# Groups of 64 rows with split fp16 products, tanh scores, and two half blocks of rows by ScalarE and GpSimd

## The chip, the cores and the metric

The kernel runs on one core of one Trainium2 chip. The metric is the device time of one execution in microseconds (us), as the median of several runs. TensorE is called PE in the profile, VectorE DVE, ScalarE ACT, GpSimd POOL and SyncE SP. Loads of TensorE's weights stand as PEld.

## What is computed

4096 tokens of 256 features (64 batches of 64) go through two blocks. The first is a mixture of experts with a shared part, chosen per batch. The second is a gated feed-forward layer with LayerNorm for every token, and for a list of tokens a second mixture of eight small experts. Cut to what matters for the second block:

```python
x1 = einsum('btd,hd->bth', x, sw1) + sb1          # h = 128
x2 = einsum('btd,hd->bth', x, sw2) + sb2
sh = ln(silu(x1) * x2)
shared_out = einsum('bth,dh->btd', sh, sw3) + sb3
x_moe = x[index_b, index_t]                       # 512 index pairs
shared_scores = sigmoid(x_moe @ sg_w.T + sg_b)
expert_scores = sigmoid(x_moe @ eg_w.T + eg_b)    # 8 experts
top1 = argmax(expert_scores + exp_bias)
weights = softmax(concat([shared_scores, top1_score]))
h1, h2 = x_moe @ ew1[e].T + eb1[e], x_moe @ ew2[e].T + eb2[e]   # for each expert e
out_e = ln(silu(h1) * h2) @ ew3[e].T + eb3[e]
final = shared_out.at[index_b, index_t].set(shared_out * weights[0] + out_top1 * weights[1])
```

The index pairs are `flat // 512` and `flat % 512` for `flat` = 0, 2, ..., 1022. Only the pairs with a second index under 64 name a token; these are 32 in batch 0 and 32 in batch 1, 64 in all. Writes to the others are dropped. The result is x plus the second block of the first block of x.

## The kernel before, in words

**First block, to about 466 us.** Chunks of 256 columns (tokens) pass TensorE one after the other: a hidden layer (line 1293, 48 matmuls) and, one chunk later, an output layer (line 1327, 48 matmuls). ScalarE applies gelu (1141), copies the result to fp16 (1148) and adds a bias to the output (1236); VectorE makes the fp16 rest (`splits`, 1529) and adds the outputs to the sum (1816); GpSimd gathers the next chunk's columns (2005 to 2012). Sixteen chunks use shared weights; between the fourteenth of them and the last two stand the experts' chunks, some 26, driven by a table that is computed on the chip. In the third to the tenth of these (`extra_step`, 1888) VectorE also adds a constant to 512 rows of x (`add_const`, 1880), which SP loads into one of two stage buffers and stores again (`stage2_loads`, 493). Later chunks sort the index list: `index`, `compare`, `placed` (1767), the packing matmuls `pack` (1424) and `listed` (1789).

**Second block, from 466 us: `stage2_*`.** Each engine has its list written out by hand. The 4096 tokens are eight blocks `k` of 512. Per block: `c_high` (ACT, 556) and `c_low` (DVE, 810) split the sum into two fp16 halves; `first` (PE, 673, 12 matmuls); `silu` (ACT, 562); `gated` (DVE, 817); `g_high` (ACT, 576) and `g_low` (DVE, 822); `centre` (PE, 686, 8 matmuls); `square` (ACT, 568, for the variance); `second` (PE, 699, 12 matmuls into four half banks); `rows` (DVE, 837), four operations that scale a half bank by the inverse root and add the token's own row; then two stores by SP (545). The inverse roots of the first four blocks are GpSimd's (`roots`, 1019), those of the last four ScalarE's and VectorE's (`root`, `late_roots`).

**The group, laid between blocks 6 and 7 and after them.** The listed tokens are worked in groups of 128 (`P`). The first group runs inside the block loop, further ones behind it only if the list is longer. Its steps: gather 128 columns, 96 by GpSimd (1005) and 32 by ScalarE (622); `router` (PE, 707); `gfirst` (716), first products of nine experts (the shared one and eight) in fp32, in sets of 1, 2, 2, 2, 2; `gsilu` (ACT, 582); `ggated` (DVE, 867); `score` (ACT, 588, sigmoid); `choose` (DVE, 874 to 882); `mix` (ACT, 592); `turn_hot` (PE, 723) and `take_hot` (DVE, 886); `weights` (DVE, 891 to 895); `gcentre` (PE, 732; ACT, 598 and 601); `pick` (PE, 744); `gvariance` (PE, 738, 9 matmuls of one column); `gsecond` (PE, 755, nine matmuls of 256 columns); `groots_in`, `groots` (DVE, 899 and 905 to 907) with `groot` (ACT, 611) between; `mixed` (DVE, 916 to 931); and `scatter` (POOL, 1042), which waits until all rows are stored. fp32 matmuls show as two records each.

TensorE's order from block 6 on: `first(6)`, `router`, `gfirst` sets 0 and 1, `centre(5)`, `second(2)`, `gfirst` sets 2 and 3, `first(7)`, `centre(6)`, `second(3)`, `gfirst` set 4, `turn_hot`, `centre(7)`, `second(5)`, `second(4)`, `gcentre`, `pick`, `second(6)`, `second(7)`, `gvariance`, `gsecond`. `second(k)` for 2, 3 and 4 waits for `rows(k - 1)`, those of 6 and 7 for `rows(4)` and `rows(5)`.

Of the kernel before, what the change touches and what calls it, by code (L numbers as in the profile page):

```python
# [104 lines left out]
MGX = MG + 1  # L105
MX = MGX * P
# [12 lines left out]
def program(nc, a):  # L119
    with ExitStack() as ctx:  # L120
# [35 lines left out]
        gam = sb("gam", [P, 2])  # L156
        bet = sb("bet", [P, 2])
        gid = sb("gid", [P, MGX], I32)
        sid = sb("sid", [P, MGX], I32)
        f4 = sb("f4", [P, 16, MG])  # L160
        kint = sb("kint", [P, 2, MG], I32)
        gams = sb("gams", [P, 2])
# [20 lines left out]
        f5 = prep[:, 1920:1920 + 3 * MGX].rearrange("p (n g) -> p n g", g=MGX)  # L183
# [92 lines left out]
        xc_in = [sem(f"xc_in{q}") for q in range(2)]  # L276
        xc_out = [sem(f"xc_out{q}") for q in range(2)]
# [53 lines left out]
        NPIECE = 4 * E + 1  # L331

# [48 lines left out]
        GC = NJ * P  # L381
# [6 lines left out]
        cgT = take(SW, 9216, [DB, P])  # L388
        w3s = take(SW, 9472, [D])
        fwr = take(SW, 9728, [NJ * 2 * DB * P])  # L390
# [6 lines left out]
        moe, moe2, xg = yw[:, 0:D], yw[:, D:2 * D], yw[:, 2 * D:3 * D]  # L397
# [5 lines left out]
        rb = stf[:, 668:677]  # L403
        eb = stf[:, 680:688]
        io8 = stf[:, 690:698]
        fb2s = stf[:, 700:701]
        rlg = stf[:, 712:721]
        rsg = stf[:, 724:733]
        rsel = stf[:, 736:744]
        rcand = stf[:, 748:756]  # L410
        roh = stf[:, 760:768]
        rm = stf[:, 772:782]
        rse = stf[:, 790:798]
        rstdg = stf[:, 800:800 + NJ]
        tmg = stf[:, 812:812 + NJ]
# [6 lines left out]
        ohT = stf[0:FE, 1024:1024 + P]  # L422
# [13 lines left out]
        cg_act = sem("cg_act")  # L436
# [12 lines left out]
        SETS = ((0, 1), (1, 2), (3, 2), (5, 2), (7, 2))  # L449
        PARTS = ((0, 4), (4, 4), (8, 1))  # L450
        MAGIC = float(0x5f3759df)

        def product(which, j):

            n = (j + 1) // 2
            c = (j - SETS[n][0] + which * 2) * P
            return ps1[2 + n % 2][:, c:c + P]

        def centre_bank(n):
            return (ps1[3][:, :], ps1[2][:, :], psy[0][:, 0:P])[n]  # L460

        def last_bank(j):
            bank = (ps1[3][:, :], ps1[2][:, :], psy[0], pst[:, :], psg[:, :])[j // 2]
            return bank[:, j % 2 * D:(j % 2 + 1) * D]
# [5 lines left out]
        def fwg(j, which, db):  # L470
            at = ((j * 2 + which) * DB + db) * P
            return fwr[:, at:at + P]
# [20 lines left out]
        def stage2_loads(sp):  # L493

            def rows_in(j):
                s = (NPIECE + j) % 2
                if j < 2:
                    sp.wait_ge(r_split, NPIECE - 1 + j)
                else:
                    sp.wait_ge(xc_out[s], 16 * (j // 2))  # L500
                sp.dma_start(stage[:, s, :].rearrange("p (n d) -> p n d", d=D),
                             a["xR"][j * FC:(j + 1) * FC, :].rearrange("(n p) d -> p n d", p=P)) \
                    .then_inc(xc_in[s], 16)

            def rows_out(j):
                s = (NPIECE + j) % 2
                sp.wait_ge(xc_made, j + 1)
                sp.dma_start(a["xc"][j], stage[:, s, :]).then_inc(xc_out[s], 16)
# [6 lines left out]
            for s in range(2):  # L515
                sp.wait_ge(xc_out[s], 16 * (NQ // 2))
# [6 lines left out]
            sp.dma_start(a["gcols"].rearrange("(g p) -> p g", p=P), gid[:, :],  # L523
# [3 lines left out]
            for dst, src in ((rwr, a["rw"]), (rb, a["rb"].partition_broadcast(P)),  # L527
                             (eb, a["eb"].partition_broadcast(P))):
                sp.dma_start(dst, src).then_inc(misc_in, 16)
            sp.wait_ge(ce8_out, 16)  # L530
            sp.wait_ge(summed_all, 1)
            for k in range(NQ):
# [4 lines left out]
                if k == 1:  # L537
                    sp.dma_start(fwr, a["fw"]).then_inc(fwr_in, 16)
# [3 lines left out]
            for k in range(NQ):  # L542
                for h in range(2):
                    sp.wait_ge(row_done, 2 * k + h + 1)
# [4 lines left out]
        def stage2_act(act):  # L549
# [29 lines left out]
            def gsilu(g, n):  # L579
                act.wait_ge(gab_done, g * 5 + (n + 1))  # L580
                for j in range(SETS[n][0], SETS[n][0] + SETS[n][1]):
                    i = nc.scalar.activation(sg[:, j * P:(j + 1) * P], product(0, j), ACT.Silu,
                                             bias=fb1[:, j:j + 1])
# [10 lines left out]
            def gcentre(g, n):  # L594
                act.wait_ge(gcen_done, g * 3 + (n + 1))
                j0, j1 = PARTS[n][0], PARTS[n][0] + PARTS[n][1]
                for lo, hi, gain in ((0, 1, 0), (1, 4, 1)) if n == 0 else ((j0, j1, 1),):
                    nc.scalar.activation(gcg32[:, lo * P:hi * P], centre_bank(n)[:, (lo - j0) * P:(hi - j0) * P],
                                         ACT.Copy, scale=gam[:, gain:gain + 1])
                cols = slice(PARTS[n][0] * P, (PARTS[n][0] + PARTS[n][1]) * P)  # L600
# [17 lines left out]
            for at in range(P - ACOLS, P, 16):  # L618
# [5 lines left out]
            for k in range(NQ):  # L624
# [20 lines left out]
            root(1)  # L645
            gcentre(0, 2)
            groot(0)

            def group(g):
                for n in range(5):  # L650
# [3 lines left out]
                for n in range(3):  # L654
# [1429 lines left out]
```

## Time and profile before

| | us |
|---|---|
| median of 3 runs (534.08 to 534.99) | 534.87 |
| the profiled execution | 534.95 |
| its span, first to last instruction | 533.3 |
| TensorE busy in the span | 523.9 (98%) |
| VectorE busy | 336.5 (63%) |
| ScalarE busy | 354.7 (67%) |
| GpSimd busy | 161.1 (30%) |

A busy share is a mean over stages. The windows view gives it stage by stage; the chain view follows the work that ended last back from the end, each piece with its start, length and line; the timeline lists instructions of an engine in order, neighbours of one line merged, with the idle time before them in brackets.

### The profile page before, as it was taken

The numbers are of one execution on the slowest core, as the hardware profiler recorded it, in microseconds if no ns is written. First come the engines' busy times: TensorE is split into PE (matmuls) and PEld (weight loads), VectorE is DVE, ScalarE is ACT, GpSimd is POOL, SyncE is SP. The second block draws the span as 40 slices with busy tenths as digits, with TensorE's granted clock in tenths as the row PEclk, the third lists the DMA queues.
The fourth block names the chain that finished last, engine by engine and source line by source line (L and its number), as shares of the span: only waits on it lengthen the run. The fifth ranks groups of instructions, "written<-read, shape, count | busy, mean of one in ns | idle before, by whom it ended". The sixth has DMA issues, their size and how long they took to land.

```text
span 533.3 us, 16257 instructions
## 1 busy us (share of the span) xinstructions
PE 523.9 (98%) x4876; PEld 454.6 (85%) x4877; DVE 336.5 (63%) x795; ACT 354.7 (67%) x817; POOL 161.1 (30%) x508
## 2 busy tenths in 40 slices
PE   8999999999999999999999999999999998999995
PEld 5888888887899988888888888888888887875875
DVE  4758966665532456567657565886775455468676
ACT  6979898874567676566556646664666565679670
POOL 0270000000225225533543433343324400097500
PEclk9999999999999999999999999999999999999998
DMA  8731444400100002332321010000000000085233
GB/s 293 229 141 26 133 143 139 133 2 1 41 1 3 4 2 80 97 105 81 120 81 41 1 17 8 2 3 2 2 3 4 2 4 6 3 326 181 89 115 131
DMA packets 29337, 37.29 MB, mean 70 GB/s; under 512 B 5365, under 2 KB 24845, under 8 KB 28990
## 3 DMA queue, kind: packets, MB, share of 16 engines
q1 hardware_dynamic: 28606, 35.45, 20.4%
q8 instruction: 46, 0.75, 0.7%
q10 hardware_dynamic: 544, 0.52, 0.3%
q14 instruction: 45, 0.37, 0.3%
q0 software_dynamic: 96, 0.20, 0.1%
HBM read 27.69 MB, written 8.53 MB: 68 GB/s over the span
## 4 chain that ended last, share of the span: by engine, by line
PE 97%; DMA 1%; DVE 1%; issue 1%; POOL 0%; POOLq 0%; DVEq 0%
PE ps_hidden L1293 43%; PE ps_out L1327 43%; PE ps_hidden L673 4%; PE ps_hidden L716 2%; PE ps_turn L699 1%; PE ps_small L699 1%; PE ps_out L686 1%; DMA W<-in_xT 1%; PE ps_out L1376 1%; PE ps_hidden L699 0%; PE ps_out L738 0%; PE ps_hidden L755 0%; PE ps_hidden L732 0%; POOL out_rows L1042 0%; DVE ytmp L931 0%
## 5 line engine op out<-in xcount | busy, mean ns | idle before, releaser
L1327 PE MATMUL ps_out<-hbuf,W 128*128 128x256 f16 (+4 forms) x2208 | 236.4, 267 | 0.0
L1327 PEld LDWEIGHTS ps_out<-hbuf,W 128*128 (+1 forms) x2208 | 205.9, 98 | 23.3
L1529 DVE TENSOR_TENSOR hbuf<-h,hbuf 128x512 f16<-128x512 f32 (+3 forms) x176 | 122.0, 710 | 81.5 <-ACT hbuf L1148 52.0
L1141 ACT ACTIVATE h<-ps_hidden,b 128x256 f32<-128x256 f32 (+2 forms) x368 | 147.2, 454 | 21.9 <-PE ps_hidden L1293 19.2
L1293 PE MATMUL ps_hidden<-xs,W 128*128 128x256 f16 (+4 forms) x1440 | 149.7, 264 | 0.3 <-issue 0.3
L1293 PEld LDWEIGHTS ps_hidden<-xs,W 128*128 (+1 forms) x1440 | 130.6, 97 | 15.1 <-issue 0.4
L1816 DVE SCALAR_TENSOR_TENSOR acc<-ytmp,wrow,acc (+2 forms) x294 | 81.2, 324 | 66.4 <-ACT ytmp L1236 56.7
L1148 ACT ACTIVATE hbuf<-h 128x512 f16<-128x512 f32 (+3 forms) x176 | 110.3, 627 | 8.9 <-ACT h L1141 0.4
L1293 PE MATMUL ps_hidden<-X,W 128*128 128x256 f16 (+1 forms) x768 | 87.0, 273 | 2.2 <-issue 1.5
L1293 PEld LDWEIGHTS ps_hidden<-X,W 128*128 128x128 f16 x768 | 74.6, 98 | 12.6 <-issue 2.1
L2005 POOL COPY xs<-X x78 | 37.9, 524 | 153.9 <-PE ps_hidden L1293 153.0
L1236 ACT ACTIVATE ytmp<-ps_out,b 128x256 f32<-128x256 f32 (+5 forms) x60 | 23.9, 455 | 89.6 <-PE ps_out L1327 89.6
L2012 POOL COPY xs<-X x104 | 38.4, 413 | 4.8 <-POOL xs L2007 4.8
L2020 POOL COPY xs<-X 128x172 f16 (+1 forms) x8 | 3.9, 540 | 99.8 <-DVE xtab L1720 99.8
L1005 POOL COPY W<-acc 128x2 f32 x96 | 20.7, 279 | 41.1 <-DVE f L1922 40.1
L2007 POOL COPY xs<-X x104 | 30.2, 332 | 0.0
L1157 ACT ACTIVATE acc<-ps_out,b 128x256 f32<-128x256 f32 x28 | 11.7, 468 | 22.3 <-PE ps_out L1327 22.3
L1537 DVE SCALAR_TENSOR_TENSOR W<-stage,W 128x1024 f16<-128x1024 f32 x16 | 19.4, 1224 | 6.2 <-ACT W L1167 6.2
L673 PE MATMUL ps_hidden<-W,F 128*128 128x512 f16 x96 | 22.0, 379 | 0.0
L1167 ACT ACTIVATE W<-stage 128x1024 f16<-128x1024 f32 x16 | 16.8, 1047 | 1.5 <-DMA stage<-in_ew 1.5
L673 PEld LDWEIGHTS ps_hidden<-W,F 128*128 128x128 f16 x96 | 9.3, 98 | 9.5
L568 ACT ACTIVATE W<-ps_out 128x128 f32<-128x128 f32 x32 | 8.4, 277 | 3.1 <-PE ps_out L686 2.9
(309 smaller groups left out, 302.0 us busy)
## 6 DMA issues: line engine op xcount, KB each, us to landing
stage<-in_ew SPq DMA_DIRECT2D x16, 512.0 KB, 4.0
stage<-in_xR SPq DMA_DIRECT2D x8, 512.0 KB, 3.9
moved_rows<-stage SPq DMA_DIRECT2D x8, 512.0 KB, 2.6
X<-moved_rows SPq DMA_DIRECT2D x8, 512.0 KB, 9.2
out_rows<-X SPq DMA_DIRECT2D x16, 256.0 KB, 2.2
W<-in_xT SPq DMA_DIRECT2D x7, 512.0 KB, 9.0
W<-in_fw SPq DMA_DIRECT2D x1, 2304.0 KB, 11.3
W<-in_sw SPq DMA_DIRECT2D x2, 512.0 KB, 6.1
```

Source lines behind the costliest of these rows:

```text
L673: mm = pe.matmul(ps1[which][:, :], fw(wp, which, db), chl[:, k % CR, 2 * xp + db, :], start=(n == 0), stop=(n == 5))
L1005: i = nc.gpsimd.tensor_copy(cgT[:, :, at + j:at + j + 1], column(col))
L1141: i = nc.scalar.activation(h32[:, j, cols], ps1[j][:, cols], ACT.Gelu_apprx_tanh, bias=b1[:, bass.ds(x * HB + hb, 1)], scale=1.0 / WS)
L1148: nc.scalar.activation(hbuf[:, bass.ds(high, 1), 0, 2 * j:2 * j + 2, 0:size] .rearrange("p o k t -> p (o k) t"), h32[:, j, 0:2 * size].rea ...
L1236: i = nc.scalar.activation(ycols[:, bass.ds(parity, 1), db, at:at + width].rearrange("p o c -> p (o c)"), psy2[:, bass.ds(parity, 1), db * ...
L1293: mm = pe.matmul(out, w1(x, wp, db, hb), rhs(xp, db, at, width), start=(n == 0), stop=(n == 5))
L1327: mm = pe.matmul(out, w2(x, wp, hb, db), h, start=(n == 0), stop=(n == 3 * HB - 1))
L1529: nc.vector.tensor_tensor(lo, src, hi, ALU.subtract).then_inc(h_ready, 1)
L1816: return nc.vector.scalar_tensor_tensor(at, y, wrow[:, bass.ds(weight, 1)], at, ALU.mult, ALU.add)
L2005: nc.gpsimd.tensor_copy(moved(front, places[j]), X[:, :, bass.ds(cols[j], NARROW)])
L2007: i = nc.gpsimd.tensor_copy(moved(back, places[j] + beside), X[:, :, bass.ds(cols[j] + NARROW, HEAD)])
L2012: i = nc.gpsimd.tensor_copy(moved(front, places[j]), X[:, :, bass.ds(cols[j], NARROW)])
```

## The change

Groups hold 64 rows (`GP`) in place of 128. The group's first products become fp16 matmuls of split operands, three per fp32 one: the experts' weights are scaled and split while the chunk loop runs, one expert per chunk from the third to the tenth, and stored to memory; the gathered columns are split by VectorE. The sets become 1, 4 and 4. Scores come from tanh and one more VectorE operation. The rows of x use one stage buffer and the experts' weights the other. For blocks 6 and 7 VectorE does two of the four row operations; for the other two ScalarE scales into `s32` and GpSimd adds. `c_low(0)` moves ahead of two of the last splits.

```diff
+GP = 64
+MGX = M // GP + 1
-        SETS = ((0, 1), (1, 2), (3, 2), (5, 2), (7, 2))
-        PARTS = ((0, 4), (4, 4), (8, 1))
+        SETS = ((0, 1), (1, 4), (5, 4))
+        PARTS = ((0, 5), (5, 4))
...
             rows_in(0)
-            for j in range(1, NQ):
-                rows_in(j)
-                rows_out(j - 1)
-            rows_out(NQ - 1)
+            expert_in(0)
+            for j in range(NQ):
+                rows_out(j)
+                if j + 1 < NQ:
+                    rows_in(j + 1)
+                expert_out(j)
+                if j + 1 < NQ:
+                    expert_in(j + 1)
...
             def score(g):
                 act.wait_ge(logit_ready, g + 1)
-                nc.scalar.activation(rsg, rlg, ACT.Sigmoid).then_inc(score_ready, 1)
+                nc.scalar.activation(rsg, rlg, ACT.Tanh, scale=0.5).then_inc(score_ready, 1)
...
                     gsilu(0, 1)
                     score(0)
+                if k == 7:
                     gsilu(0, 2)
-                    gsilu(0, 3)
-                if k == 7:
                     mix(0)
-                    gsilu(0, 4)
             root(0)
             square(NQ - 1)
             gcentre(0, 0)
+            root(1)
             gcentre(0, 1)
-            root(1)
-            gcentre(0, 2)
+            act.wait_ge(late_rstd, 1)
+            for k in (6, 7):
+                act.wait_ge(u_done, k + 1)
+                for n in (2, 3):
+                    i = nc.scalar.activation(s32[:, k % 2, (n - 2) * D:(n - 1) * D], row_bank(k, n), ACT.Copy,
+                                             scale=rstd[:, k * MG + n:k * MG + n + 1])
+                i.then_inc(rows_scaled, 1)
             groot(0)
...
             def gfirst(g, s):
-                if s >= 2:
-                    pe.wait_ge(gg_made, g * 5 + (s - 1))
+                if s == 0:
+                    pe.wait_ge(cg_split, g + 1)
+                if s == 2:
+                    pe.wait_ge(gg_made, g * 3 + 1)
                 for j in range(SETS[s][0], SETS[s][0] + SETS[s][1]):
                     for which in range(2):
-                        for db in range(DB):
-                            mm = pe.matmul(product(which, j), fwg(j, which, db), cgT[:, db, :],
-                                           start=(db == 0), stop=(db == DB - 1))
+                        n = 0
+                        for wp, xp in ((0, 0), (0, 1), (1, 0)):
+                            for db in range(DB):
+                                mm = pe.matmul(product(which, j), fwg(j, wp, which, db), cgh[:, xp * DB + db, :],
+                                               start=(n == 0), stop=(n == 5))
+                                n += 1
...
                 centre(k - 1)
                 if k >= 4:
                     second(k - 4)
-                if k == 6:
+                if k == 7:
                     gfirst(0, 2)
-                    gfirst(0, 3)
-                if k == 7:
-                    gfirst(0, 4)
-                    turn_hot(0)
             centre(NQ - 1)
             second(5)
             second(4)
-            for n in range(3):
+            turn_hot(0)
+            for n in range(2):
                 gcentre(0, n)
...
-                for n in range(MG):
+                for n in range(MG if k < 6 else 2):
                     row = xw[:, n, k * D:(k + 1) * D]
...
+            def halve_group(g):
+                dve.wait_ge(cg_pool, g + 1)
+                dve.wait_ge(cg_act, 1)
+                hi, lo = cgh[:, 0:DB, :], cgh[:, DB:2 * DB, :]
+                glinks(g)(nc.vector.tensor_copy(hi, cgT))
+                nc.vector.tensor_tensor(lo, cgT, hi, ALU.subtract).then_inc(cg_split, 1)
...
                 dve.wait_ge(score_ready, g + 1)
+                glink(nc.vector.tensor_scalar(rsg, rsg, 0.5, 0.5, ALU.mult, ALU.add))
...
                 if k == 5:
                     rows(1)
+                    halve_group(0)
                 if k == 6:
                     ggated(0, 1)
                     rows(2)
+                if k == 7:
                     ggated(0, 2)
-                    ggated(0, 3)
                     choose(0)
             rows(3)
             take_hot(0)
-            ggated(0, 4)
             weights(0)
...
                 i.then_inc(cg_pool, 1)
+                roots(0)
                 roots(1)
                 x_rows(0)
+                for k in (6, 7):
+                    pool.wait_ge(x_rows_in[k], 16)
+                    pool.wait_ge(rows_scaled, k - 5)
+                    rows = xw[:, 2:4, k * D:(k + 1) * D]
+                    nc.gpsimd.tensor_tensor(rows, rows, s32[:, k % 2, :].rearrange("p (n d) -> p n d", d=D),
+                                            ALU.add).then_inc(rows_added, 1)
+                    pool.wait_ge(rows_added, k - 5)
...
+                if 3 <= r < 3 + FE:
+                    e = expert_of(act, r)
+                    gelus(r + R0, e, js=(0, 1), high=parity)
+                    act.wait_ge(fws_in, 16 * (r - 2))
+                    nc.scalar.activation(fwp[:, 0:512], stage[:, 0, 0:512], ACT.Copy, scale=WS).then_inc(fws_high, 1)
+                    gelus(r + R0, e, js=(2, 3), high=parity)
...
+            def low_expert(j):
+                dve.wait_ge(fws_high, j + 1)
+                nc.vector.scalar_tensor_tensor(fwp[:, 512:1024], stage[:, 0, 0:512], WS, fwp[:, 0:512],
+                                               ALU.mult, ALU.subtract).then_inc(fws_split, 1)
...
-            splits(last + (R0 + 2), parity)
+            splits(last + (R0 + 2), parity, js=(0, 1))
+            c_low(dve, 0)
+            splits(last + (R0 + 2), parity, js=(2, 3))
```

`low_expert` runs after the splits of its chunk. `pack` makes nine lists of 64 where it made five of 128.

## Rows read from the trace of the kernel before

**Rows 1.** Windows by stage: time, busy of each engine (instructions), granted clock, DMA share, GB/s.
```profile
240.00:466.00 226.00, 224.37 (x2070) 200.29 (x2068) 144.62 (x382) 137.06 (x301) 74.68 (x203) 1.00 0.08 23
```

**Rows 2.** Chain of waits in order of time: start, length, what, instructions.
```profile
117.58 0.12 PE ps_small L1362 x2
...
178.33 5.32 PE ps_out L1327 x144
...
380.99 0.48 PE ps_small L1424 x20
...
496.05 2.59 PE ps_hidden L673 x12
...
498.98 2.78 PE ps_hidden L716 x24
501.76 0.45 PE ps_out L686 x8
502.21 0.66 PE ps_turn L699 x6
...
511.60 1.79 PE ps_hidden L716 x16
...
516.57 1.72 PE ps_hidden L732 x4
...
521.86 1.90 PE ps_out L738 x18
...
526.46 0.88 PE ps_turn L755 x4
...
530.25 1.02 POOL out_rows L1042
```

**Rows 3.** Timeline of VectorE, last 26 us: start, length, line, operation, [idle before].
```profile
507.92 1.13 DVE L867 SCALAR_TENSOR_TENSOR hbuf<-ps_hidden,fb,hbuf 128x128 f32<-128x128 f32 x4 [1.20 <-ACT hbuf L582]
508.96 0.16 DVE L874 TENSOR_TENSOR stage<-stage 128x8 f32<-128x8 f32 x1
...
510.58 0.75 DVE L817 SCALAR_TENSOR_TENSOR W<-ps_hidden,stage,W 128x512 f32<-128x512 f32 x1
...
514.92 0.13 DVE L891 TENSOR_SCALAR stage<-stage 128x1 f32<-128x1 f32 x1
...
516.70 0.88 DVE L837 SCALAR_TENSOR_TENSOR X<-ps_turn,stage,X 128x256 f32<-128x256 f32 x2 [0.43 <-PE ps_small L699]
...
518.28 1.65 DVE L837 SCALAR_TENSOR_TENSOR X<-ps_hidden,stage,X 128x256 f32<-128x256 f32 x4
519.84 0.48 DVE L911 TENSOR_SCALAR ytmp<-ps_out,stage 128x256 f32<-128x256 f32 x1
...
523.82 0.16 DVE L899 TENSOR_SCALAR stage<-ps_out 128x9 f32<-128x9 f32 x1
...
524.51 0.17 DVE L906 TENSOR_TENSOR stage<-stage 128x8 f32<-128x8 f32 x1
...
528.80 0.48 DVE L926 SCALAR_TENSOR_TENSOR ytmp<-ps_small,stage,ytmp 128x256 f32<-128x256 f32 x1
```

**Rows 4.** Timeline of ScalarE in the same stretch.
```profile
503.26 0.65 ACT L576 ACTIVATE W<-W 128x512 f16<-128x512 f32 x1
...
507.26 1.15 ACT L582 ACTIVATE hbuf<-ps_hidden,fb 128x128 f32<-128x128 f32 x4
```

**Rows 5.** Timelines of GpSimd and of VectorE where they overlap, 156 to 160 us.
```profile
156.96 3.13 POOL L2030 TENSOR_SCALAR acc<-acc,b 128x512 f32<-128x512 f32 x2
...
157.78 0.52 DVE L1529 TENSOR_TENSOR hbuf<-h,hbuf 128x344 f16<-128x344 f32 x1 [1.93 <-ACT hbuf L1148]
158.86 0.71 DVE L1529 TENSOR_TENSOR hbuf<-h,hbuf 128x344 f16<-128x344 f32 x1 [0.56 <-ACT hbuf L1148]
```

**Rows 6.** The page's DMA issues: count, size, median us to landing.
```profile
out_rows<-X SPq DMA_DIRECT2D x16, 256.0 KB, 2.2
```

**Rows 7.** Windows after TensorE's last work, columns as in rows 1.
```profile
530.00:531.00 1.00, 0.00 (x0) 0.00 (x0) 0.00 (x0) 0.00 (x0) 0.75 (x1) 0.73 0.00 0
```

More of the change, by code:

```diff
@@ L275, in program @@
         c0_mm, c0_ready = sem("c0_mm"), sem("c0_ready")
[L276 to L277 removed]
+        xc_in, xc_out = sem("xc_in"), sem("xc_out")
+        fws_in, fws_out, fws_high, fws_split = sem("fws_in"), sem("fws_out"), sem("fws_high"), sem("fws_split")
         xc_made = sem("xc_made")
@@ L331, in program @@
         NPIECE = 4 * E + 1
+        fwp = stage[:, 0, 512:1024].bitcast(F16)
         def expert_loops(eng, start, step):
@@ L617, in stage2_act @@
             c_high(1)
-            for at in range(P - ACOLS, P, 16):
+            for at in range(GP - ACOLS, GP, 16):
                 act.load(cols, ctab[0:1, at:at + 16])
@@ L779, in stage2_pe @@
             second(4)
-            for n in range(3):
+            turn_hot(0)
+            for n in range(2):
                 gcentre(0, n)
@@ L792, in group @@
                 router(g)
-                for s in range(5):
+                for s in range(3):
                     gfirst(g, s)
                 turn_hot(g)
-                for n in range(3):
+                for n in range(2):
                     gcentre(g, n)
@@ L827, in late_roots @@
                 dve.wait_ge(root_made, q - 1)
-                link(nc.vector.reciprocal(rstd[:, two], roots2[:, two]))
+                if q == 3:
+                    nc.vector.reciprocal(rstd[:, two], roots2[:, two]).then_inc(late_rstd, 1)
+                    dve.wait_ge(late_rstd, 1)
+                else:
+                    link(nc.vector.reciprocal(rstd[:, two], roots2[:, two]))
             def rows(k):
@@ L976, in group @@
                 begin()
-                for n in range(5):
+                halve_group(g)
+                for n in range(3):
                     ggated(g, n)
@@ L1014, in gather @@
                 x_rows(g)
-                for at in range(0, P, 16):
+                for at in range(0, GP, 16):
                     i = copies(at, addresses(g, at, 0))
@@ L1730, in index @@
                 dve.wait_ge(idx_in, 2 * 16)
-                for q in range(2):
-                    dve.wait_ge(xc_out[q], 16 * (NQ // 2))
+                dve.wait_ge(xc_out, 16 * NQ)
+                dve.wait_ge(fws_out, 16 * FE)
                 link(nc.vector.tensor_copy(kk, kint[:, :, :]))
@@ L1893, in extra_step @@
                     add_const(r - 3)
+                    step(r, parity, lambda: low_expert(r - 3))
+                    return
                 if r == NRMIN - 9:
@@ L1991, in stage_columns @@
                 if r == NRMIN - 8:
-                    for q in range(2):
-                        pool.wait_ge(xc_out[q], 16 * (NQ // 2))
+                    pool.wait_ge(xc_out, 16 * NQ)
+                    pool.wait_ge(fws_out, 16 * FE)
                     nc.gpsimd.iota(iot, pattern=[[1, MX]], base=-MX, channel_multiplier=0,
```

238 lines of the change are left out of this document (127 added, 111 removed).

## The prediction

> **What bounds the kernel now.** First the windows by stage, to see which engine has no time left: in 240 to 466 us TensorE is busy 224.4 of 226 us, VectorE 144.6 and ScalarE 137.1, and the DMA share is 0.08 [rows 1]. Then the chain of waits through the last 40 us: it is TensorE's until 527.34, then VectorE's, then GpSimd's scatter from 530.25 to 531.27 [rows 2]. Last the timelines of VectorE and ScalarE, for the order of their small steps there [rows 3, 4]. The reader is to see that up to 523.8 VectorE and ScalarE run a step behind TensorE, under cover of its 72 records at L716. Taking those away uncovers them.
>
> The profiled run took 534.95 us: span 533.3 and 1.65 around it. The median of the runs is 534.87. The sum is made against 534.95.
>
> **Removed from TensorE.** The group's first products are 72 records in three pieces, 2.78 for 24 and 1.79 for 16 [rows 2], so 0.115 each and 8.3 in all. They become 108 fp16 matmuls of 64 columns. The piece of 144 matmuls in parts of 128, 64 and 43 columns took 5.32, or 0.111 per three; a 128-column one costs 0.45 / 8 = 0.056, so 64 and 43 columns share 0.055. The 2-column matmuls of the pack take 0.48 / 20 = 0.024, and 43 columns no less, so 64 columns cost 0.027 to 0.031 [rows 2]. At 0.029 it is 3.1, saved 5.2. The centring falls from 1152 to 576 columns: 1.72 for its first 1024, so about 1.0 saved. The variance loads 64-column weights: 18 records at 0.06 (two such took 0.12 at L1362) in place of 1.90, saved 0.8; bounds 0 and 0.95. The pack grows from 20 to 36 records at 0.024, +0.38, in a stage where TensorE is the bound, so all of it counts; bound 0, if narrower weights load faster. The last products stay, as their moving side is 256 columns as before. On TensorE alone that is 6.6 less. It is not what the end gains.
>
> **The walk along the new order.** Two of the three sets of products now stand ahead of the second layer of block 2, the third only behind that of block 3. Times are without the 0.38.
> - TensorE leaves the first layer of block 6 at 498.64 and the router at 498.98 [rows 2]. GpSimd's gather, now 32 columns, is long done. The new split of the gathered columns, two small VectorE operations of about 0.45 with the link, starts at 498.5 and ends with the router. 60 x 0.029 brings 500.7, where it was 501.76: 1.0 ahead.
> - Centring 0.45, then ScalarE's squares; its copy of g started 1.05 after the centring (503.26 against 502.21) [rows 2, 4], so now at 502.2. Copy 0.5, then four silus: 1.15 at 128 columns, some 0.05 less each at 64: 503.8. VectorE's four gates took 1.04 (507.92 to 508.96) [rows 3], now 0.8: 504.7 with 0.1 for the handover. Then the row block 2, 1.6 for four: 506.3, where it was 506.7. The lead is down to 0.4.
> - TensorE meanwhile has 0.45 + 1.31 + 2.59 + 0.45, to 505.5, and waits for that row block until 506.4: the first new stall, 0.9. Second layer of block 3 and 48 products: 509.1. Centring 7 and the second layer of block 5: 510.85.
> - Silus of the last set until 510.2, gates 511.1. The choice of expert took 1.62 (508.96 to 510.58) and has one operation more, 0.2: 512.9. Only then the row block 3: 514.5. TensorE, whose second layer of block 4 needs that block's banks, stands from 510.85 to 514.6: a stall of 3.7. Most of the saving goes here. The two table loads that tanh scores spare ScalarE lie under these waits and give nothing.
> - That second layer ends at 515.9, where it was 516.57. But the turn of the one-hot now comes behind it, and its copy and the weights, 1.35 from 514.92 to the 516.27 at which VectorE was free [rows 3], behind that. Row block 4 starts at 517.75, where it was 516.70: 1.05 behind.
> - Blocks 4 and 5 take 3.15 (516.70 to 519.84), the picked row and the roots 0.6. Of blocks 6 and 7 VectorE has half, 1.6 saved: 523.1. TensorE's second layer of block 7 waits for row block 5 and ends at 522.3, the variance 1.1 later: 523.4. The step at L899 starts at 523.45, where it was 523.82.
>
> That is 0.37 ahead, and the pack's 0.38 takes it: net 0. The 5.47 from L899 to the end of L926 (523.82 to 529.29) is VectorE's chain and keeps its length. The scatter's issue of 1.02 is left as it is; with 64 rows in place of 128 it could lose half.
>
> **What the new work on rows adds.** ScalarE's four scalings of 256 columns take less than its 0.65 for 512 [rows 4], some 0.42 each, and end at 523.3, ahead of the root. GpSimd's two adds of 128x512 have no row. The nearest is its 128x512 tensor-scalar, 3.13 for two [rows 5]: I take 1.57, bounds 0.8 and 2. They run at about 522.8 to 526.1, and their stores, at 2.2 to landing [rows 6], are done by 529, under VectorE's chain. But VectorE's two small products at L906 and L907, 0.69 after L899 [rows 3], have two inputs in SBUF each and fall on the second add. At 158.86 such a VectorE operation took 0.71 in place of 0.52, when it met the beginning of a GpSimd operation that started near 158.5; the one at 157.78, in the middle of the GpSimd operation before, took its 0.52 [rows 5]. So GpSimd keeps VectorE out for some 0.5 of 1.57 with one input. With two inputs I take 1.0, and with it 0.7 for the products' delay, bounds 0 and 1.6. VectorE is the bound there, so 0.7 counts.
>
> The Trainium skill (SBUF — State Buffer, Who interferes with whom) has it that a GpSimd operation and a VectorE operation with two SBUF inputs shut each other out for a whole instruction. The operation at 157.78 does not bear that out for this kind, so the forecast does not go by it. By that rule the time would be that of the second rival.
>
> **The chunk loop.** Each of eight chunks gets a VectorE split of 128x512 (0.75 for that shape at L817), a ScalarE copy (0.65 at L576) and two transfers of 256 KB. VectorE and ScalarE are free 81 and 89 of 226 us [rows 1]; 6 and 5 us fit. On SP each store is queued ahead of the next load, one pair of rows and one of expert weights per chunk of some 10.5 us. Cost: nothing. If a load came late, ScalarE's wait would hold the third and fourth gelu of that chunk, and TensorE would lose what exceeds a cover of about 4 us. The earlier subtraction of block 0 lies between two splits that TensorE needs only at 472: nothing.
>
> **Rivals.**
> - The clock falls in the stall of 3.7. In 530 to 531 the granted clock averages 0.73, on its way from 2.4 to 1.2 GHz, some 3 us after TensorE's last work at 527.34 [rows 2, 7]. The second layer of block 4 at half speed costs 1.3 on the path, and if blocks 6 and 7 are slow too, up to 2.7: 535.6 + 1.4 = 537.0, slower. It decides if the fall comes before 514.6, when that layer starts. Against it: the trace has no such fall with work still to come.
> - GpSimd's add holds VectorE for all of its 1.57: 534.95 + 1.6 = 536.5.
> - The adds pass beside VectorE's products: 534.9.
> - The short steps shrink with their columns by more than the 0.05 each. If silus and gates took half of 128 columns, both handovers would lose 0.9 together, twice: 533.8. Against it: much of a short step in the rows is the same whatever its size, 0.16 to 0.23 for 8 columns [rows 3].
> - The list does not fit 64 rows, and a second pass runs. The reference's indices have 64 valid places, so it fits; a pass would add at least the 5.47 of its last chain: 541.
>
> **How the numbers follow.** Forecast: 534.95 + 0 + 0.7 = 535.6, own range 534.9 to 536.2, chance 0.42. Clock 0.30, whole add 0.08, adds beside 0.10, shrinking steps 0.09, second pass 0.01. What this kernel's measurement can tell from no change is 0.2%, 1.07 us. The same: most of the forecast, the adds beside and some of the rest, 0.49. Slower: the clock, the whole add and a margin, 0.41. Faster: 0.10. The range goes down to 534.1, between the adds beside and the shrinking steps, and up to 537.4 for the clock.
>
> **What would show it.** Right: a wait of TensorE of 3 to 4 us ahead of the second layer of block 4 and one of about 0.9 ahead of block 3, products at 0.03 each, L899's step within 0.5 of 523.8, a late or long product at L906 or L907 beside a GpSimd add. Wrong: no stall of 3.7 (then faster by up to 3), products at 0.05 (2.3 more), a granted clock under 1 after 513, new waits of TensorE in the chunk loop.

## The result, and the profile after

The median is 535.36 us (20 runs, 534.38 to 537.13), where before has 534.96 in the same session (20 runs, 534.08 to 535.90). The ratio is 1.0014, 95% interval 1.0007 to 1.0020: no difference by the 0.2% of the prediction, with the forecast at 535.6. The profiled execution took 535.29, its span 533.6.

First the windows view of after in the chunk loop, which answers to [rows 1] (time, busy us of PE, PEld, DVE, ACT, POOL, granted clock, DMA share, GB/s). TensorE has no gap there, with the experts' splits in the loop. ScalarE does wait there: 1.92 to 2.14 us for the experts' load in seven of the eight chunks (the copy, L1312).

```profile
240.00:466.00 226.00, 226.00 (x2096) 202.06 (x2095) 147.61 (x389) 141.00 (x308) 72.52 (x206) 1.00 0.12 36
```

Then the chain of waits of after (start, length, what), the pack, the start of the second block and the tail; it answers to [rows 2].

```profile
380.96 1.23 PE ps_small L1479 x36
...
447.80 5.24 PE ps_hidden L1348 x48
...
468.86 2.59 PE ps_hidden L701 x12
...
497.88 1.92 PE ps_hidden L748 x60
...
503.66 1.58 DVE X L872 x4
505.28 0.83 PE ps_turn L727 x6
...
506.76 1.42 PE ps_hidden L748 x48
508.20 0.94 ACT hbuf L606 x4
509.16 0.86 DVE hbuf L902 x4
...
511.70 1.67 DVE X L872 x4
513.42 0.83 PE ps_turn L727 x6
...
515.60 2.26 PE ps_hidden L763 x4
517.86 1.04 PE ps_out L776 x2
518.90 1.39 PE ps_turn L727 x6
520.30 1.28 PE ps_small L727 x6
521.58 1.34 PE ps_hidden L727 x12
522.91 1.15 PE ps_out L770 x18
524.09 0.17 DVE stage L942
...
524.77 0.39 DVE stage L949
```

Lines have moved: the first layer is L701, the second L727, the products L748, the centring L763, the pick L776, the variance L770, the row operations L872, the step on the variance L942. In the tail the chain leaves TensorE from 503.46 to 505.28 and from 508.20 to 513.42. In the first stretch it passes the gates and row block 2. In the second it passes the silus of the last set, the gates, the choice and row block 3. TensorE's timeline shows what that costs: 0.69 us idle ahead of the second layer of block 3, 3.49 ahead of that of block 4. The second layer of block 6 then takes 2.67 (L727 at 518.90 and 520.30), that of block 7 1.34. The granted clock says why; the windows of after, and below them one of before:

```profile
514.00:514.50 0.50, 0.50 (x7) 0.45 (x5) 0.00 (x0) 0.50 (x6) 0.00 (x0) 1.00 0.98 313
514.50:515.00 0.50, 0.50 (x5) 0.19 (x3) 0.00 (x0) 0.12 (x2) 0.00 (x0) 0.68 0.98 342
515.00:521.00 6.00, 5.60 (x18) 3.01 (x18) 5.04 (x16) 1.83 (x6) 0.00 (x0) 0.50 0.43 142
521.00:522.00 1.00, 1.00 (x9) 0.80 (x8) 0.29 (x1) 0.33 (x1) 0.00 (x0) 0.75 0.69 242
```

```profile
500.00:524.00 24.00, 24.00 (x201) 20.22 (x201) 17.50 (x54) 15.17 (x50) 2.31 (x7) 1.00 0.36 118
```

The column ahead of the last two is the granted clock: 2.4 GHz until 514.5, 1.2 GHz from 515 to 521. In before it is 1.00 throughout 500 to 524, where TensorE is busy for all 24 us.

In these two executions after is ahead up to the start of the second block: 468.86 against 470.01. A wait of 1.52 us ("issue") in the last chunk's hidden layer, in before, is absent: after's 48 matmuls there run in one piece of 5.24. This lead isn't in every execution: in the profiles of experiments 1 to 7, whose chunk loop is after's, the second block starts at 469.15 to 469.56, in that of before with tanh alone at 469.13.

### The profile page after: what moved, and what is told of

The parts are those of the page before. It is cut to its first block, busy times and chain, and to the rows that moved or that the text cites. A ratio compares the mean times of both kernels' runs of the same rounds, so it can differ in the third digit from the quotient of the medians.

```text
span 533.6 us, 16258 instructions
## 1 busy us (share of the span) xinstructions
PE 521.6 (98%) x4926; PEld 449.1 (84%) x4927; DVE 339.6 (64%) x802; ACT 356.6 (67%) x825; POOL 148.5 (28%) x447
## 4 chain that ended last, share of the span: by engine, by line
PE 94%; DVE 3%; DMA 1%; issue 1%; ACT 0%; POOL 0%; SPq 0%; POOLq 0%; DVEq 0%
PE ps_out L1382 43%; PE ps_hidden L1348 43%; PE ps_hidden L701 3%; DVE X L872 1%; DMA W<-in_sw 1%; PE ps_turn L727 1%; PE ps_small L727 1%; PE ps_out L1431 1%; PE ps_hidden L748 1%; PE ps_out L714 0%; PE ps_hidden L763 0%; DVE ytmp L974 0%; PE ps_hidden L727 0%; PE ps_small L1479 0%; PE ps_out L770 0%
## 5 line engine op out<-in xcount | busy, mean ns | idle before, releaser
L2071 POOL COPY xs<-X x78 | 35.9, 499 | 154.3 <-PE ps_hidden L1348 149.3
L2078 POOL COPY xs<-X x104 | 38.4, 413 | 4.8 <-POOL xs L2073 4.8
L2073 POOL COPY xs<-X x104 | 28.7, 316 | 0.0
L701 PE MATMUL ps_hidden<-W,F 128*128 128x512 f16 x96 | 22.0, 379 | 0.0
L1049 POOL COPY W<-acc 128x2 f32 x32 | 8.0, 307 | 38.1 <-DVE f L1986 38.1
L701 PEld LDWEIGHTS ps_hidden<-W,F 128*128 128x128 f16 x96 | 9.3, 98 | 9.6
L1312 ACT ACTIVATE stage<-stage 128x512 f16<-128x512 f32 x8 | 5.0, 628 | 14.2 <-DMA stage<-in_fw 14.2
```

The costliest lines, as they stand in the source:

```text
L701: mm = pe.matmul(ps1[which][:, :], fw(wp, which, db), chl[:, k % CR, 2 * xp + db, :], start=(n == 0), stop=(n == 5))
L2071: nc.gpsimd.tensor_copy(moved(front, places[j]), X[:, :, bass.ds(cols[j], NARROW)])
L2073: i = nc.gpsimd.tensor_copy(moved(back, places[j] + beside), X[:, :, bass.ds(cols[j] + NARROW, HEAD)])
L2078: i = nc.gpsimd.tensor_copy(moved(front, places[j]), X[:, :, bass.ds(cols[j], NARROW)])
```

## The experiments

Each ratio is to the runs of before of the same session, 95% interval in brackets. Before's medians in the three main sessions were 534.59, 534.63 and 534.39.

**1. After again (e5_after_again).** No edit.

> After, unchanged, for its own spread beside the runs of before and of the three kernels that follow. Theory (the clock falls in the stall of 3.5 us in some executions only, and that is worth 1.4 us): median 535.2 to 535.5, its executions with a mean granted clock of 0.995 and more near 535.0, those of 0.992 and 0.993 near 536.2. Rival (the spread has another cause): no order of the times by the clock.

Measured: 535.33 (11 runs, 534.37 to 536.42), 1.0011 [1.0002, 1.0020]. Every run has the mean clock of its whole span, so the two sets can be sorted by it:

| mean granted clock | after, first 20 runs: count, mean us | after again, 11 runs: count, mean us |
|---|---|---|
| 0.992 | 7, 536.26 | 1, 536.42 |
| 0.993 to 0.995 | 6, 535.55 | 8, 535.26 |
| 0.996 and 0.997 | 7, 534.99 | 2, 535.00 |

The order is that of the theory; the ends lie 1.3 us apart in the larger set; in the smaller each end rests on one or two runs. This execution's profile has the fall in another place, though the stall ahead of the second layer of block 4 is the same (3.50):

```profile
514.00:518.00 4.00, 3.31 (x19) 1.97 (x19) 2.26 (x9) 2.40 (x14) 0.00 (x0) 1.00 0.40 135
518.00:519.00 1.00, 0.22 (x2) 0.21 (x3) 1.00 (x3) 0.57 (x2) 0.00 (x0) 0.98 0.12 41
519.00:522.00 3.00, 3.00 (x16) 2.13 (x14) 2.26 (x8) 0.51 (x2) 0.00 (x0) 0.50 0.99 333
```

These are its windows, columns as above. The clock lasts through the stall at 510.4 to 513.9 and falls only at 519, behind a second, shorter idle time (1.08 ahead of the second layer of block 6). So the place and length of the fall differ between executions of one kernel.

**2. The stall without the idle engine (e2_filler).**

```diff
             second(5)
+            pe.wait_ge(gg_made, 2)
+            for n in range(28):
+                pe.matmul(ps1[3][:, D:2 * D], Cm, V0[:, 0, :], start=True, stop=True)
             second(4)
```

> After, with 28 matmuls of 256 columns, whose results nothing reads, put on TensorE between the second layers of blocks 5 and 4, where it stands for 3.5 us: 28 at 0.11 us fill 3.1 of it. The stall for VectorE stays as it is, only TensorE isn't idle. Theory (the fall of the clock in that stall costs time in many executions): granted clock 1.00 from 510 to 524, the second layer of block 6 takes 1.3 and not 2.7 us, the product ahead of it 1.1 and not 2.3; median 534.4 to 534.9, 0.5 to 1 below after, and the runs within 1 us of each other. Rival (the slower matmuls lie under VectorE's work, the clock costs nothing): 535.4, and the same spread of nearly 3 us as after.

Measured: 534.63 (12 runs, 533.97 to 536.87), 1.0010 [0.9998, 1.0023]. Its timeline of TensorE, the windows of the same stretch, and the step on the variance in VectorE's timeline:

```profile
510.04 3.22 PE L811 MATMUL ps_hidden<-V,stage 128*128 128x256 f16 x28
513.70 0.83 PE L727 MATMUL ps_turn<-V,W 128*128 128x256 f16 x6 [0.44 <-DVE X L875]
...
518.55 0.83 PE L727 MATMUL ps_turn<-V,W 128*128 128x256 f16 x6 [1.08 <-DVE X L875]
519.21 0.82 PE L727 MATMUL ps_small<-V,W 128*128 128x256 f16 x6
```

```profile
516.00:518.00 2.00, 1.47 (x6) 0.57 (x4) 1.89 (x6) 1.50 (x6) 0.00 (x0) 1.00 0.00 0
518.00:520.00 2.00, 1.45 (x12) 1.09 (x12) 2.00 (x7) 0.33 (x2) 0.00 (x0) 1.00 0.67 225
```

```profile
522.77 0.16 DVE L945 TENSOR_SCALAR stage<-ps_out 64x9 f32<-64x9 f32 x1 [0.19 <-PE ps_out L770]
```

The clock stays at 1.00 and the second layer of block 6 takes 1.5 in place of 2.67. VectorE's second row operations still set when it may begin. What the clock costs is read from the start of the second block to the step on the variance: 53.62 here (469.15 to 522.77), 55.23 in after (468.86 to 524.09), 55.07 in after again (469.35 to 524.42). So the fall costs some 1.5 us in a profile that has it. The times don't show that much. The median is 0.7 below after's first, but the two sets were run in different sessions, and before's median was 0.4 lower in this one. By the ratios to before, 1.0010 against 1.0014 and 1.0011, the kernel with the filler can't be told from after. The theory's second half missed outright: the spread didn't close. Four of the twelve runs lie at 536.25 to 536.87, two of them at a clock of 0.998. The mean clock doesn't set those two apart from the faster runs, so what slowed them stays open.

**3. Row block 3 ahead of the choice (e1_rows_first).**

```diff
                 if k == 7:
+                    rows(3)
                     ggated(0, 2)
                     choose(0)
-            rows(3)
             take_hot(0)
```

> After, with VectorE's row block 3 moved ahead of the gates of the last set and of the choice of expert. Theory (most of TensorE's saving is lost in the stall ahead of the second layer of block 4, which waits for row block 3, which VectorE does behind the choice): the stall of 3.5 us goes. Row block 3 then runs at 507 to 508.6, the gates and the choice end at about 511.7 as now, row block 4 starts near 513.3 in place of 516.7, and the time is 531 to 532, 3.4 to 5 us below after; the granted clock stays at 1.00 until TensorE has finished. Rival (VectorE's own sequence of gates, choice, weights and row blocks is the bound, whatever TensorE waits for): row block 4 starts where it did, time 535.0 to 535.4.

Measured: 532.63 (5 runs, 532.23 to 534.13), 0.9959 [0.9947, 0.9972]; 2.7 below after's median, and 2.4 if each is taken against its own runs of before; that is less than foretold. In TensorE's timeline the stall of 3.49 is gone, and a wait of 1.54 for ScalarE's squares appears:

```profile
510.43 0.82 PE L727 MATMUL ps_turn<-V,W 128*128 128x256 f16 x6
...
515.43 1.08 PE L776 MATMUL ps_out<-ytmp,stage 8*64 8x256 f32 x2 [1.54 <-ACT W L592]
516.44 1.46 PE L727 MATMUL ps_turn<-V,W 128*128 128x256 f16 x6
517.69 1.49 PE L727 MATMUL ps_small<-V,W 128*128 128x256 f16 x6
518.97 2.77 PE L727 MATMUL ps_hidden<-V,W 128*128 128x256 f16 x12
```

The clock fell there too, in this execution (534.13, mean 0.993, the slowest of the five), and both second layers that follow run at half speed. ScalarE had put the mix, a table load of 1.28 and a root ahead of those squares, and row block 4 waited for that root.

**4. Four steps in another order (e6_small_order).** On top of the third experiment:

```diff
             take_hot(0)
-            weights(0)
-            late_roots(2)
             rows(4)
             rows(5)
+            weights(0)
...
-                    mix(0)
-            root(0)
             square(NQ - 1)
+            mix(0)
             gcentre(0, 0)
...
                 x_rows(0)
+                roots(2)
```

`rows(4)` and `rows(5)` wait for GpSimd's roots in place of ScalarE's.

> After, with four steps in another place: row block 3 ahead of the last set's gates and of the choice; row blocks 4 and 5 ahead of the weights; the inverse roots of blocks 4 and 5 by GpSimd, which is idle then, in place of ScalarE's root, whose table load of 1.3 us stood ahead of row block 4; ScalarE's squares of block 7 ahead of the mix. Theory (what the change saves on TensorE is lost in waits for VectorE's order, and in the clock that falls in them): row block 4 starts near 512.6 (516.7 in after, 514.6 with only row block 3 moved), no wait of TensorE over 1 us is left between 500 and 518, the clock stays at 1.00 through them, the step on the variance starts at 519.4 to 520.4 in place of 524.1, and the time is 530.0 to 531.5. Rival (the clock falls in these waits too): the second layers of blocks 6 and 7 take 2.7 each, 532.5 to 533.5.

Measured: 530.70 (5 runs, 530.12 to 530.97), 0.9922 [0.9909, 0.9936]: 4.6 below after. No idle time of TensorE between 506 and 522 is over 0.52, and the clock stays at 1.00. VectorE's timeline, and GpSimd's:

```profile
512.47 0.85 DVE L871 SCALAR_TENSOR_TENSOR X<-ps_turn,stage,X 128x256 f32<-128x256 f32 x2
...
518.93 0.15 DVE L941 TENSOR_SCALAR stage<-ps_out 64x9 f32<-64x9 f32 x1
...
519.60 1.19 DVE L948 TENSOR_TENSOR stage<-stage 64x8 f32<-64x8 f32 x1
```

```profile
518.33 2.43 POOL L1104 TENSOR_TENSOR X<-X,W 128x512 f32<-128x512 f32 x2 [11.52 <-ACT W L671]
```

Row block 4 starts at 512.47 (516.74 in after), the step on the variance at 518.93 (524.09). That is 5.2 earlier there, or 5.8 counted from the start of the second block (49.40 from 469.53, against 55.23). The second experiment parts it: with the old order and the clock at 1.00 it was 53.62, so some 1.6 of the 5.8 is the clock and 4.2 the order. At the end 0.8 of it is given back: the first small product (L948) now takes 1.19 and ends at 520.79, when GpSimd's second add ends (518.33 + 2.43 = 520.76).

**5. How long an add keeps VectorE out (e7_late_add).**

```diff
                     pool.wait_ge(rows_scaled, k - 5)
+                    if k == 7:
+                        pool.wait_ge(groot_made, 1)
```

> After, with GpSimd's second add held back until ScalarE has made the group's roots, so that it starts just ahead of VectorE's first small product with two inputs in SBUF (524.77 in after). Theory A (such an operation of VectorE is kept out for as long as the add runs): the product ends when the add ends, 1.0 to 1.2 us after it started in place of 0.38. Theory B (the one the forecast took: GpSimd keeps VectorE out for about a third of an operation, at its beginning): the product takes 0.3 to 0.5. The time: 0.7 more than after by A, 0.0 to 0.1 by B; this is near what can be told apart, so the row decides.

Measured: 536.91 (5 runs, 535.87 to 539.29), 1.0038 [1.0025, 1.0051], with the clock as low as 0.983, so the time isn't the add's alone. The row decides, as set down. GpSimd's timeline and VectorE's:

```profile
527.95 1.18 POOL L1107 TENSOR_TENSOR X<-X,W 128x512 f32<-128x512 f32 x1 [2.33 <-ACT stage L635]
```

```profile
528.05 1.09 DVE L949 TENSOR_TENSOR stage<-stage 64x8 f32<-64x8 f32 x1
```

The add runs until 529.13, the product until 529.14: theory A. In after the same product ends at 525.15, 0.02 behind the second add; it lost little (0.38 for 0.16 in the run without the adds, experiment 7) because the add was nearly done.

**6. The add behind the products (e9_held_add, e11_held_less).** On top of the fourth experiment the second add waits for the first multiply-add (e9, the diff), or only for the second product (e11, `gstep` at 15).

```diff
+                    if k == 7:
+                        pool.wait_ge(moe_step[0], 1)
```

> The kernel with four steps in another place (530.7), with GpSimd's second add held back until the first of VectorE's last multiply-adds is done, so that it runs behind the two small products, beside operations of VectorE with one input in SBUF and one in PSUM. In the kernel without this the first small product took 1.19 us, from 519.60 to 520.79, and GpSimd's adds ran from 518.33 to 520.76. Theory (an add of GpSimd and an operation of VectorE with two inputs in SBUF shut each other out for a whole operation, others pass): the product is back to 0.16 to 0.17, the multiply-adds keep 1.25 for three, and the time is 1.0 less, 529.5 to 530.0. Rival (the add holds up the multiply-adds in the same way, or its store comes too late for the scatter): 530.5 to 531.5.

> As the kernel with the held add (530.18), but the second add waits only for the second small product and not for the first multiply-add behind it, so it starts 0.5 to 0.6 us earlier, at 520.0 to 520.1 in place of 520.65. In that kernel the add's store landed at 525.25, 1 us behind the end of VectorE's last operation (524.26), and the scatter waited for it. Theory (what the held add lost was the late store): 0.5 less, 529.5 to 529.9, and the scatter starts 1.7 to 2.0 us behind VectorE's last operation, where it was 1.9. Rival (the store lands when it did, as its 3.4 us depend on other transfers): 530.2.

Measured: 530.18 (5 runs), 0.9921 [0.9907, 0.9934], and 530.60 (5 runs), 0.9920 [0.9906, 0.9933]. By their intervals neither can be told from the fourth experiment. VectorE's timeline of e9, the last store in its chain, and the chain of e11:

```profile
519.62 0.16 DVE L948 TENSOR_TENSOR stage<-stage 64x8 f32<-64x8 f32 x1
...
520.40 1.25 DVE L973 SCALAR_TENSOR_TENSOR ytmp<-ps_hidden,stage,ytmp 64x256 f32<-64x256 f32 x3
```

```profile
521.85 3.40 DMA out_rows<-X
```

```profile
519.88 1.18 POOL X L1106
...
521.08 3.84 DMA out_rows<-X
```

The product is back to 0.16, and the multiply-adds, with one input in PSUM, run beside the add undisturbed. But now the last store ends the chain: it lands 3.40 (e9) and 3.84 (e11) after the add, and the scatter waits for all stores. The add of e11 starts 0.77 earlier than that of e9 (520.65), and its store lands only 0.33 earlier. So e9 lies between its two theories, right on the product and wrong on the end, and for e11 the rival's mechanism holds, though the time is 0.4 above its figure: a wait for the add gave way to one for its store. What makes the store land no sooner was not tried.

**7. The half rows undone (e3_all_rows_dve).** All four operations of blocks 6 and 7 on VectorE; the scalings and the adds are gone.

```diff
-                for n in range(MG if k < 6 else 2):
+                for n in range(MG):
```

> After, with all four row operations of blocks 6 and 7 on VectorE again; ScalarE's four scalings and GpSimd's two adds are gone. Theory (the halves are a gain that the rest of the change spoils): VectorE has 1.6 us more ahead of the group's last chain, of which some 0.7 fit into its waits ahead of row blocks 6 and 7, and the small product beside the second add is back to 0.17 from 0.38: 0.7 to 1.4 slower than after, 536.1 to 536.8. Rival 1 (the adds hold VectorE by about what the halves save): 535.4. Rival 2 (the adds cost more than the halves save): 534.7 or less.

Measured: 536.31 (6 runs), 1.0027 [1.0015, 1.0039], 1.0 above after's first median and 0.7 to 0.9 by the ratios to before. The small product takes 0.16 there. This is within the theory's range, but it isn't the halves' alone. In this execution the clock fell earlier, so that the second layer of block 4 was slow and row block 4 started 49.04 behind the start of the second block (469.53 to 518.57), where it was 47.88 in after and 47.68 with the filler. From there to the step on the variance it took 6.89, against 5.94 with the filler, whose clock stayed at 1.00, and 7.35 in after. So the halves save some 0.95 ahead of that step where the clock holds; where it falls, as in after, the slow second layers take that and more. What they are worth in the median of after isn't shown.

**8. Tanh alone (e4_before_tanh).** Before with `ACT.Tanh`, `scale=0.5` and one `tensor_scalar` more.

> Before, with the scores by tanh and one more VectorE operation, nothing else changed. Theory (the two table loads lie under other work): as before, 534.6 to 535.2. Rival (one load of 1.3 us is on the path): 533.6. A second thing to look at: TensorE's wait of 1.52 us in the middle of the last chunk's hidden layer, at 448.7, which after doesn't show. If it belongs to the program of before and its place in memory, it stands here too; if it came by chance in one execution, it is gone.

Measured: 534.30 (11 runs), 1.0001 [0.9992, 1.0010]: nothing, as forecast. The wait in the last chunk stands in its profile too, in the same place, with 0.89 for 1.52.

**9. The pack and the place of the code (e10_before_pack).**

```diff
                                        start=(g == 0), stop=(g == MG - 1))
+                for n in range(16):
+                    mm = pe.matmul(psg[0:64, 26:28], oh16[:, n % MG, 0:64], vals[:, n % MG, :],
+                                   start=True, stop=True)
```

> Before, with 16 more matmuls of two columns and 64-column weights behind the 20 of the pack, whose results nothing reads: the number of records that after has. Theory 1 on their cost (the profile of after: 36 records in 1.23 to 1.30 us): the pack takes 0.7 more, and 534.6 becomes 535.3. Theory 2 (the forecast): 0.38 more, 535.0. On TensorE's wait in the last chunk's hidden layer, 1.52 and 0.89 us in two profiles of before's program behind the 13th of 48 matmuls, 0 to 0.55 ahead of the first in seven of after's: if the wait goes with the place of these instructions in TensorE's program, it moves to the first matmul or near it, since 16 matmuls and their weight loads stand ahead of it; if not, it stays behind the 13th.

Measured: 533.73 (11 runs, 533.55 to 533.99), 0.9987 [0.9978, 0.9996]. More work, and faster: neither theory foretold the sign. Its timeline of TensorE:

```profile
381.52 0.67 PE L1427 MATMUL ps_small<-vals,stage 128*64 128x2 f16 x16
382.12 2.79 PE L1327 MATMUL ps_out<-hbuf,W 128*128 128x256 f16 x24
...
447.63 5.40 PE L1293 MATMUL ps_hidden<-X,W 128*128 128x256 f16 x48
```

The 16 cost 0.60 (381.52 to 382.12). The wait behind the 13th matmul is gone, and none stands ahead of the first. So it goes with what stands ahead of it in TensorE's program; by the medians it is worth 534.39 + 0.60 - 533.73 = 1.3 us. Why it waits isn't shown, but the DMA view has a lead. On the queue that the profile names "instruction" (q8) a packet of 16 KB moves at 447.6 in before and 446.9 with tanh alone, 2.6 and 2.5 ahead of the end of the wait. In the six profiles of after's variants with a wait of 0.15 to 0.55 it is 2.5 to 2.8. Where there is no wait, here and in after, after again and the filler, the packet comes 3.1 to 3.4 ahead of the first matmul. Such packets pass every three to four us there. That fits a wait for TensorE's own instructions to arrive, but the view doesn't say whose packets these are, and the 16 matmuls moved the time as well as the place.

**10. The loop's new work twice (e8_double_split).**

```diff
+                    nc.scalar.activation(fwp[:, 0:512], stage[:, 0, 0:512], ACT.Copy, scale=WS).then_inc(again_a, 1)
+                    act.wait_ge(again_a, r - 2)
                     nc.scalar.activation(fwp[:, 0:512], stage[:, 0, 0:512], ACT.Copy, scale=WS).then_inc(fws_high, 1)
```

and VectorE's split in the same way.

> After, with ScalarE's copy and VectorE's split of the experts' weights done twice in each of the eight chunks. Theory (both lie in idle time of their engines in the chunk loop and cost nothing): as after, 535.2 to 535.6, TensorE busy in 240 to 466 as in after (226.0 of 226). Rival (the copy delays the third and fourth gelu of its chunk and TensorE waits for them): 8 times up to 0.6 us, 536 to 540.

Measured: 540.62 (4 runs), 1.0109 [1.0088, 1.0130]. The rival held. Its groups by line, 160 to 470 us (busy, mean ns | idle before, what ended it):

```profile
L1385 PE MATMUL ps_out<-hbuf,W 128*128 128x256 f16 (+5 forms) x1501 | 157.0, 264 | 1.8 <-DVE hbuf L1587 1.8
L1351 PE MATMUL ps_hidden<-xs,W 128*128 128x256 f16 (+3 forms) x1392 | 146.8, 265 | 1.1 <-ACT h L1190 0.7 <-issue 0.3
```

TensorE waits 2.5 us for gelus and for the splits that follow them. The second block starts 4.3 later than in after again (473.69 against 469.35), nearly all of it lost between 258 and 299 us; another 1.3 is in the tail, where the clock fell twice (56.34 to the step on the variance against 55.07). The added work of the engines isn't the whole cause. An expert's load may start only when the store of the one before has landed, so load, copy, split and store form a round. ScalarE's copies start 11.4 to 11.9 us apart here from the second on, where a chunk takes 10.5, and its waits for the load grow from 2.6 to 3.9 us. In after they start 10.3 to 10.6 apart and the waits stay near 2. A single copy and split cost nothing because the round keeps pace with the chunks; a longer round falls behind.

## Why the prediction came out right, and which of its steps did not

The forecast of 535.6 rests on a sum of 0 and 0.7. The measured 0.4 is made of other terms. What follows compares the two profiled executions with that sum.

- **The walk** held. Stalls of 0.9 and 3.7 were foretold in front of the second layers of blocks 3 and 4; 0.69 and 3.49 came, each ended by the row block named. Products at 0.029 each measured 0.030 to 0.032, the variance 1.15 for 1.1, ScalarE's scalings 0.42 each as taken. The third and fourth experiments show that these waits are where the saving went: with VectorE's steps in another order the same instructions of TensorE give 4.6 us, some 1.6 of it through the clock.
- **The clock** was left to a rival at 0.30. It fell in this execution and in all other profiles that keep the stall idle; the mean clock of 0.992 says the same of the longer runs that have no profile. Up to the step on the variance the tail is 1.42 longer than before's (468.86 to 524.09, against 470.01 to 523.82). By the walk it should have been 0.37 shorter, so 1.8 are missing. The second layer of block 6 accounts for 1.36 (2.67 for 1.31). The centring and the pick account for some 0.5: at full clock they take 1.14 and 0.57, as in the fourth experiment, and would have been done when row block 4 was, 518.40, in place of 518.90. The filler, at full clock, gives 1.6 by experiment: 53.62 for 55.23. The rival put 1.4 on the fall and had it decided by whether it came before the second layer of block 4. It came 1.2 behind the start of that layer and cost its time at block 6. The step that failed is "against it: the trace has no such fall with work still to come". Before had no stall of that length with work still to come (its longest was the 1.52 at 448.7, at a clock of 1.00), so its absence said little of one of 3.7; the prediction's own sign of being wrong, a granted clock under 1 after 513, is what the windows show.
- **The adds** cost 0.2, not 0.7, and the mechanism was wrong. The prediction had GpSimd keep VectorE out for a third of an operation, at its beginning, from the one undisturbed row at 157.78 [rows 5]. Experiments 4 and 5 show a product kept out until the add ends, for 1.19 and 1.09. The Trainium skill (SBUF — State Buffer, Who interferes with whom) says that whichever of the two comes first has the shared ports for a whole instruction; the trace agrees for these adds. It came out cheap because the adds take 1.17, not 1.57, and the second had begun 0.8 before L949. Why the operation at 157.78 went through was not tried.
- **The pack** costs 0.75 (1.23 for 0.48), not 0.38: a record with 64-column weights took 0.034 where 0.024 was carried over from 128-column ones. The 16 alone cost 0.60.
- **The wait in the last chunk** is a term that the prediction didn't have. It read the chunk loop by its busy share (224.4 of 226 [rows 1]) and took no notice that 1.5 of the missing 1.6 was one gap. The change moved it: 1.52 less in these two executions. Over the profiles it is 0.89 and 1.52 in before's kind and 0 to 0.55 in after's, so in other executions it is worth less.
- **The chunk loop** cost nothing, as said. But the loads did come late, which the prediction had only as an if: ScalarE waits 1.9 to 2.1 for seven of eight, under the cover of about 4 us that it gave. That VectorE and ScalarE had 81 and 89 us free was not the measure; the round of one buffer was, as the doubled work shows.

In the profiled execution, then, the clock and the pack cost 1.8 and 0.4 more than the sum held; the vanished wait and the cheaper adds gave back 1.6 (1.52 and the 0.10 of issue ahead of it) and 0.5. From 535.6 that leads to 535.7, and 535.29 was measured; of the 0.4 left, 0.3 lie ahead of 468.86 (1.15 gained there, against 1.6 less 0.75 for the pack). The time was met by the walk, and by four misses that cancel, which is luck.

## What to carry to other kernels

When a change takes work from the engine that bounds a stage, walk the order of the engine that follows it. The saving ends at the first wait, and moving a handful of small steps there can be worth more than the change: here 0.4 lost became 3.9 gained. Price a new stall of TensorE with the clock that may fall in it, and let neither engine's share nor a row without such a stall speak against it. Before crediting an edit, compare the two profiles ahead of the stage it touches, since a wait there can go with the place of the code. And where a buffer is filled, used, stored and filled again, count the length of its round beside the free time of the engines.

## What the runs showed of the hardware that was not expected

- 16 more matmuls made the kernel 0.13% faster, by moving instructions; the runs' spread also closed to 0.44 us (533.55 to 533.99), from 0.8 us for before in that session.
- The clock's fall comes at different times in executions of one kernel: from 514.5 to 521.5 in one profile of after, from 519 to past 522 in the other, both behind the same stall of 3.5.
- The exclusion works both ways. In after, a GpSimd operation of 8 columns takes 1.22 in place of 0.20 while VectorE's subtraction with two inputs in SBUF runs; before's roots have the same pattern in the same stretch (1.22 at 487.39), so it could have been read there. First GpSimd's timeline of after, then VectorE's:

```profile
485.95 0.20 POOL L1080 TENSOR_TENSOR stage<-stage 128x8 f32<-128x8 f32 x1
486.23 1.22 POOL L1077 TENSOR_TENSOR stage<-stage 128x8 f32<-128x8 f32 x1
```

```profile
486.18 1.22 DVE L839 TENSOR_TENSOR W<-acc,W 128x1024 f16<-128x1024 f32 x1
```
